# Seven tiles' last-table rows: 128 single transfers by SyncE in place of one gather by GpSimd

**Trace summary.** How to read it: one execution, slowest core, us unless ns; L and a number is a source line. 1 busy time by engine, 2 the same in 40 slices (tenths; PEclk the granted TensorE clock), 3 DMA queues, 4 the chain that set the end, 5 groups by cost and what they waited for, 6 DMA issues and landing times.

```text
span 569.4 us, 8684 instructions
## 1 busy us (share of the span) xinstructions
PE 523.2 (92%) x3192; PEld 443.2 (78%) x3192; DVE 265.7 (47%) x522; ACT 229.1 (40%) x504; POOL 402.6 (71%) x423
## 2 busy tenths in 40 slices
PE   1997789999999999999898999999898989989896
PEld 0785678888888889888787878788787869778785
DVE  3985764445353535344342535244343534344442
ACT  4464573524352535352432425343342425334241
POOL 6777777777777777777777777777777777777200
PEclk9998899999999999999998999999999999999999
DMA  7754743333333333333333333333333334333100
GB/s 175 221 154 87 187 94 52 54 54 51 56 50 52 54 51 53 52 52 53 52 55 51 51 53 53 54 53 51 53 53 52 52 53 52 53 52 55 24 1 1
DMA packets 16926, 36.67 MB, mean 64 GB/s; under 512 B 7792, under 2 KB 8048, under 8 KB 16912
## 3 DMA queue, kind: packets, MB, share of 16 engines
q0 software_dynamic: 13312, 27.29, 29.8%
q1 hardware_dynamic: 3504, 9.20, 5.5%
q10 hardware_dynamic: 96, 0.00, 0.0%
HBM read 36.46 MB, written 0.01 MB: 64 GB/s over the span
## 4 chain that ended last, share of the span: by engine, by line
PE 52%; POOL 27%; issue 10%; DMA 4%; DVE 3%; ACT 2%; SPq 1%; ACTq 0%; DVEq 0%
POOL ring L354 27%; PE banks L770 17%; PE banks L711 13%; PE banks L635 7%; PE banks L746 4%; PE turned L645 4%; PE banks L720 3%; DMA ring<-tables,rows 3%; PE banks L751 2%; PE banks L729 1%; DMA staged<-bot_w 1%; DVE h L563 1%; SPq L316 0%; DVE w_top L521 0%; ACT vecs L413 0%
## 5 line engine op out<-in xcount | busy, mean ns | idle before, releaser
L354 POOL DMA_INDIRECT ring<-tables,rows x416 | 401.5, 965 | 128.3 <-issue 123.4
L770 PE MATMUL banks<-w_top,z 128*128 128x512 f32 x768 | 196.7, 402 | 3.1 <-DVE w_top L521 1.6
L770 PEld LDWEIGHTS banks<-w_top,z 128*128 128x128 f32 x768 | 139.3, 189 | 33.4 <-ACT z L450 3.7
L711 PEld LDWEIGHTS banks<-vecs 128*123 128x123 f32 x1024 | 115.5, 191 | 5.1 <-issue 4.1
L711 PE MATMUL banks<-vecs 128*123 128x104 f32 x1024 | 117.3, 273 | 1.8 <-ACT vecs L413 1.3
L384 ACT ACTIVATE vecs<-turned 128x512 f32<-128x512 f32 (+1 forms) x56 | 56.5, 1010 | 114.1 <-PE turned L645 113.9
L588 DVE COPY dots<-banks 32x208 f32<-32x208 f32 (+1 forms) x128 | 67.6, 528 | 74.1 <-PE banks L711 72.9
L431 ACT ACTIVATE dots<-banks 32x208 f32<-32x208 f32 x128 | 67.9, 531 | 75.1 <-PE banks L711 74.3
L527 DVE COPY vecs<-turned 128x512 f32<-128x512 f32 (+1 forms) x56 | 56.0, 1001 | 53.6 <-PE turned L645 53.3
L645 PE MATMUL turned<-ident,ring 128*128 128x128 f32 x416 | 64.2, 276 | 16.7 <-DMA ring<-tables,rows 16.6
L645 PEld LDWEIGHTS turned<-ident,ring 128*128 128x128 f32 x416 | 49.4, 142 | 28.3 <-issue 12.4
(11 more groups left out here) (60 smaller groups left out, 357.3 us busy)
## 6 DMA issues: line engine op xcount, KB each, us to landing
ring<-tables,rows POOLq DMA_INDIRECT x416, 3.3
staged<-top_w SPq DMA_DIRECT2D x12, 512.0 KB, 4.2
staged<-dense SPq DMA_DIRECT2D x6, 128.0 KB, 4.8
staged<-bot_w SPq DMA_DIRECT2D x1, 512.0 KB, 6.6
b_rows<-top_b SPq DMA_DIRECT2D x1, 512.0 KB, 6.0
w_rows<-top_w SPq DMA_DIRECT2D x1, 512.0 KB, 6.9
staged<-bot_w SPq DMA_DIRECT2D x3, 64.0 KB, 2.2
rows<-indices SPq DMA_DIRECT2D x1, 182.0 KB, 2.6
```

The source lines that it names most:

```text
L354: nc.gpsimd.indirect_dma_start(out=ring[:, f, :], out_offset=None, in_=table_rows, in_offset=bass.IndirectOffsetOnAxis(ap=rows[:, k, f:f + ...
L711: last = nc.tensor.matmul(dot_banks[n][0:DOT_ROWS, g // 4, g % 4 * P:g % 4 * P + 4 * TABLES], group.rearrange("p q f -> p (q f)")[:, 0:DOT ...
L770: last = nc.tensor.matmul(C[:, c, :], z0[:, zs, k, :], w_top1[:, ws, k, outputs(c)], start=at == 0, stop=at == len(products) - 1)
```

**Old kernel.**

- time, median of 3 runs (lowest to highest): 572.75 us (570.13 to 573.59)
- the profiled execution's own time: 571.18 us
- its span: 569.4 us
- PE busy: 523.2 us (92% of the span)
- POOL busy, as the profile counts it: 402.6 us (71%)
- ring<-tables,rows on POOL (L354): 416 gathers, 401.5 us busy, mean 965 ns; 123.4 us of idle time before them is "issue"
- median from a gather's issue to its landing: 3.3 us
- PE, wait before the transposes for a gather: 16.6 us
- share of the chain that ended last: PE 52%, POOL 27%, issue 10%, DMA 4%

**Reference program.**

```python
x = relu(dense @ bot_w0.T + bot_b0); x = relu(x @ bot_w1.T + bot_b1); x = relu(x @ bot_w2.T + bot_b2)
ly = vmap(lambda W, idx: W[idx])(emb_W, lS_i)      # (26, 2048, 128): row lS_i[t, b] of table t
T = concatenate([x[:, None, :], transpose(ly, (1, 0, 2))], axis=1)     # (2048, 27, 128)
Z = einsum('bid,bjd->bij', T, T)                   # kept where i > j
R = concatenate([x, Z[:, LI, LJ]], axis=1)         # (2048, 479)
z = relu(R @ top_w0.T + top_b0); z = relu(z @ top_w1.T + top_b1)
p = sigmoid(z @ top_w2.T + top_b2)
```

**Patch.** For tiles 3, 5, ..., 15 (seven tiles) GpSimd leaves out the gather of the last table. Before that, SyncE writes these tiles' row numbers, which lie one to a partition, to a list in DRAM and reads them back into one partition. It then loads them 32 at a time into registers and issues, for each sample, one transfer of one row of 512 B from the address in the register to that sample's partition of a new tile `spare`. It starts on the next of the seven tiles when all transfers of the one before have landed and its last unit has been transposed. TensorE takes the last table from `spare` in these tiles, and its waits count accordingly.

```diff
 NU = len(UNITS)
 NT = BATCH // P
 
+BY_ROW = TABLES - 1
+FIRST_BY_ROW = 3
+TILES_BY_ROW = (NT - FIRST_BY_ROW + 1) // 2
+AT_ONCE = 32
+
 COL_B1, COL_B2, COL_LAST = 0, M2, M2 + 1
 COLUMNS = COL_LAST + 1
 STAGED = 1024
@@ -165,6 +170,9 @@
         ring = sb("ring", [P, TABLES, D], F32)
         vecs = sb("vecs", [P, GROUPS, 4, PITCH], F32)
         dots = sb("dots", [P, TABLES, PITCH], F32)
+        spare = sb("spare", [P, D], F32)
+        row_list = sb("row_list", [1, TILES_BY_ROW * P], I32)
+        row_lists = nc.dram_tensor("row_lists", (TILES_BY_ROW, P), I32, kind="Internal").ap()
         w_top0 = sb("w_top0", [P, 2, 4, TOP], F32R)
         x_all = sb("x_all", [P, BATCH], F32)
         x = sb("x", [P, 2, P], F32R)
@@ -199,6 +207,8 @@
         rows_step = sem("rows_step")
         gathered = [sem(f"gathered{u}") for u in range(NU)]
         turns = sem("turns")
+        lists_out, list_in = sem("lists_out"), sem("list_in")
+        rows_by_sp = sem("rows_by_sp")
         act_kept, dve_kept = sem("act_kept"), sem("dve_kept")
         x_kept = sem("x_kept")
         x_high, x_low = sem("x_high"), sem("x_low")
@@ -326,6 +336,25 @@
                     for row, values in ((b1_rows, top_b1), (w2_rows, top_w2)):
                         sp.dma_start(row[:, :, :].rearrange("p a n -> p (a n)"),
                                      values.to_broadcast([P, TOP])).then_inc(rows_in, 16)
+
+            sp.wait_ge(rows_step, 8)
+            sp.dma_start(row_lists.rearrange("t p -> p t"), rows[:, FIRST_BY_ROW::2, BY_ROW],
+                         allow_slow_non_contiguous=True).then_inc(lists_out, 16)
+            sp.wait_ge(lists_out, 16)
+            sp.dma_start(row_list[:, :], row_lists.rearrange("(o t) p -> o (t p)", o=1)).then_inc(list_in, 16)
+            sp.wait_ge(list_in, 16)
+            numbers = [sp.alloc_register(f"row_number{n}") for n in range(AT_ONCE)]
+            for t in range(TILES_BY_ROW):
+                if t > 0:
+
+                    sp.wait_ge(rows_by_sp, 16 * P * t)
+                    sp.wait_ge(turns, (FIRST_BY_ROW + 2 * (t - 1)) * NU + NU)
+                for at in range(0, P, AT_ONCE):
+                    sp.load(numbers, row_list[0:1, t * P + at:t * P + at + AT_ONCE])
+                    for n, number in enumerate(numbers):
+                        row = sp.snap(number, min_val=0, max_val=TABLES * ROWS - 1)
+                        sp.dma_start(spare[at + n:at + n + 1, :], table_rows[bass.ds(row, 1), :])\
+                          .then_inc(rows_by_sp, 16)
             sp.wait_ge(probs_made, 1)
             columns_ = 2 * (TILES - 1)
             sp.dma_start(out[:, 0:columns_], probs[:, 0:columns_]).then_inc(sent, 16)
@@ -351,6 +380,8 @@
             def gather_unit(k, u):
                 first, count = UNITS[u]
                 for f in range(first, first + count):
+                    if f == BY_ROW and k in range(FIRST_BY_ROW, NT, 2):
+                        continue
                     nc.gpsimd.indirect_dma_start(
                         out=ring[:, f, :], out_offset=None, in_=table_rows,
                         in_offset=bass.IndirectOffsetOnAxis(ap=rows[:, k, f:f + 1].bitcast(U32), axis=0))\
@@ -640,9 +671,19 @@
                 n = NU * k.half + u
                 if not (k.loop is None and k.number == 0 and u < 2):
                     pe.wait_ge(dve_kept if n % 2 else act_kept, k.turned(n))
-                pe.wait_ge(gathered[u], k.count(16 * UNITS[u][1], 16 * UNITS[u][1]))
-                for c in range(UNITS[u][1]):
-                    last = nc.tensor.transpose(turned[n % 2][:, c, :], ring[:, UNITS[u][0] + c, :], ident[:, :])
+                first, count = UNITS[u]
+                if first + count <= BY_ROW or k.loop is None:
+                    pe.wait_ge(gathered[u], k.count(16 * count, 16 * count))
+                else:
+
+                    pe.wait_ge(gathered[u], k.both(16 * (2 * count - 1), 16 * count * (k.number + 1) - 16 * k.half))
+                    if k.half:
+                        pe.wait_ge(rows_by_sp, k.both(16 * P, 16 * P))
+                for c in range(count):
+                    row_of = ring[:, first + c, :]
+                    if first + c == BY_ROW and k.half and k.loop is not None:
+                        row_of = spare[:, :]
+                    last = nc.tensor.transpose(turned[n % 2][:, c, :], row_of, ident[:, :])
                 last.then_inc(turns, 1)
 
             def parts_of(w, k, cols_):
```

**Predicted.** SyncE's serial loop was to bind the kernel: start at 80 us, plus 7 rounds of 73.4 us, plus 36 us after the last transposes, plus 2 us from span to time, about 632 us, likely between 561 and 720.

**Effect.** The edit cost 1.2% of the run time.

| | before | after |
|---|---|---|
| time, median | 572.58 us (570.13 to 573.59, 5 runs) | 578.46 us (577.62 to 581.08, 5 runs) |
| ratio to before, 95% interval | | 1.012 (1.0098 to 1.0141) |
| the profiled execution's own time | 571.18 us | 581.08 us |
| its span | 569.4 us | 579.1 us |

The change makes the kernel 1.2% slower. The profiled execution of after was the slowest of its five, and that of before lies 1.4 us under its median, so the 9.7 us between the two spans is more than the 5.9 us between the medians.

A forecast was written before the change was run, and what follows sets the result against it.

The forecast's parts named there:

- The mechanism: End of the run: a new serial loop through SyncE, seven rounds of 73.4 us, makes TensorE wait in every second tile.
- GpSimd's saving: GpSimd, last part of the run: seven gathers fewer at 1.25 us each, 8.75 us, giving 564 us if nothing else binds.
- The break-even: SyncE's loop: seven rounds from 80 us to about 533 us allow 64.7 us a round, 0.48 us a row.
- The step that failed: SyncE's cost per row: estimated at 0.55 us, against 0.45 us for a fixed-address issue; with 3 us, 73.4 us a round.
- The start of the loop: SyncE, free of weights at 71.3 us, starts its rounds near 80 us once the list is written and read back.
- The other side: SyncE's issue at most 0.45 us, register work hidden, round about 61 us: GpSimd sets the end, 564 us; faster by over 1%: 0.34.

**Why the prediction was right about the direction and wrong about the size.**

The main cause of the slower time: behind the first of the seven tiles, SyncE's rounds (load row numbers, issue 128 rows, wait for the last to land and be transposed) are the path that sets the end, and a round takes 64.9 us where the kernel before did the same two tiles in 63.7 us. Six rounds make 7.6 us of the 9.7 us between the profiled executions. What fills the round is SyncE's own work, not the transfers: with rows at fixed addresses, so without loads and register work, the kernel took 564.68 us; with one load of 2.1 us in each round moved ahead of the wait for landing and transposes it took 567.77 us. The change as made took 578.46 us, the kernel before about 573 us.

- *The mechanism: a serial loop through SyncE replaces GpSimd's gathers as the limit.* Right. The chain that ended last runs through SyncE for 49% of the span after the change. With all of GpSimd's gathers put back on top, the kernel took 579.26 us against 578.46 us.
- *GpSimd's saving: 7 x 1.25 = 8.75 us, 564 us if nothing else binds.* Right. The last gather starts 8.0 us earlier, and the kernel with rows at fixed addresses, where SyncE's round no longer binds, took 564.68 us.
- *The break-even: 64.7 us a round, 0.48 us a row.* Nearly right, and by chance: it was worked out as seven rounds from 80 us on, while six count, from 153 us on, and both give nearly the same. Measured in the chain before it was 63.7 us; the round is 64.9 us, 0.488 us a row. The kernel is only 1% slower because the round missed by only 1.3 us.
- *The step that failed: 0.55 us a row, reached by adding 0.10 us of register work, loads included and with no row behind it, to a fixed-address issue of 0.45 us.* The row came out at 0.488 us. The round was forecast at 73.4 us and measured at 64.9 us, and 6 x 8.5 = 51 us is nearly the whole distance from the forecast 632 us. Both parts were wrong, in opposite directions. The 0.45 us was the pitch of three issues in a row that write 32 partitions each, 0.42 us an issue; one-row transfers at fixed addresses came every 0.30 us. The register part cost not 0.10 but about 0.19 us a row (0.488 - 0.30): 0.42 - 0.30 = 0.12 us for the register instructions and the gaps around them, and 8.5 us of loads a tile, 0.066 us a row. With the base right and the 0.10 us kept, the same sum would have given 128 x 0.40 + 3 = 54 us a round, far below break-even, and a faster kernel. So that the direction was right is in part luck.
- *The start of the loop near 80 us.* Off by 10 us, since the list's 896 numbers of 4 bytes took 12.7 us to land in DRAM and SyncE's first row went out at 89.6 us. It cost nothing, by luck: I estimate that the last row of the first of the seven tiles landed only 0.6 to 1.2 us before TensorE came to it at about 152.6 us. The sum counted seven rounds; six count, from the transposes of the first of the seven tiles on. With 73.4 us a round the two ways of counting agree by chance (80 + 73.4 = 153.4 us).
- *The other side, 564 us with an issue of at most 0.45 us and its register work hidden.* It did not come about. The issue from a register took 0.22 us, half of what this allowed, but its register work is not hidden: it stands between the issues in the chain.

The Trainium skill's page "Perfetto Trace Analysis", section "DMA Instruction — HWDGE (DVE, Sync)", says that the profile's span of such an issue lasts until all its descriptors are generated and the excess semaphore increments are made. By that an issue with less to describe may be shorter, and the rows agree only in part: 0.42 us for 32 partitions and 0.22 us for one row, but 0.33 us for 128 partitions. The issues of three kinds, in the kernel before, after the change, and with rows at fixed addresses (ns, min/median/max):

```profile
L322 SPq DMA_DIRECT2D staged<-top_w x12: 327/328/347, 10.9 to 71.0; - x12
L356 SPq DMA_DIRECT2D spare<-tables x896: 224/225/312, 89.6 to 540.5; - x180
L355 SPq DMA_DIRECT2D spare<-tables x896: 222/252/480, 87.0 to 500.6; - x180
```

The first writes 128 partitions and is mostly issued behind a wait, the other two write one row. The last shows that one shape has no single price either: without register work between them the same issues took up to 0.48 us. What sets the price of an issue stays open. The term should have been given as a range, not taken from the nearest issue at hand.

Of a lower clock as a cause there is little. TensorE's clock does fall behind the waits after the change; time by windows of PE (window, length, busy (x), granted clock, DMA share, GB/s):

```profile
217.20:220.40 3.20, 3.18 (x9) 0.50 0.35 62
...
537.90:541.90 4.00, 0.64 (x5) 0.93 0.00 1
541.90:545.00 3.10, 3.10 (x10) 0.53 0.01 3
545.00:549.00 4.00, 4.00 (x40) 1.00 0.00 0
```

Behind two of these waits, through which TensorE stood idle for 4.5 and 3.4 us, the granted clock was 0.50 and 0.53 of full speed, near the lower of its two levels, 1.2 GHz; in the last window it was the full 2.4 GHz. In the loop this stretches only the two transposes, 0.70 us against 0.44 us where the load ran ahead of the waits, about 0.26 us of a round; behind the last tile's transposes it stands for at most 0.8 us. That the rounds do not hang on it is seen with all of GpSimd's gathers put back: there the transposes took 0.44 us in the last round and these times in three others (start us, us, what), and six rounds still took 389.6 us, as after the change.

```profile
281.41 0.45 PE turned L684 x2
411.81 0.46 PE turned L684 x2
476.71 0.46 PE turned L684 x2
```

**What to carry to other kernels.**

When work moves to another engine, look for the loop that it closes there, and price one round in full: issues, register instructions, the gaps between them, loads, landing and the consumer. The price of one issue does not carry over to another: here the prices ran from 0.22 us for one row to 0.42 us for 32 partitions, and the forecast that took the nearest one was off by 0.15 us a row in its base. Here the round lay within 2% of break-even (64.9 against 63.7 us), and one load moved ahead of a wait decided the sign: it took the kernel from 1.2% slower to 0.9% faster than before.

**What the runs showed of the hardware.**

- SyncE issued single rows of 512 B from a register address every 0.42 us: 0.225 us the issue (median of 896), 0.044 us and 0.029 us the two register instructions, and the rest gaps of 0.03 to 0.05 us between all of them. At fixed addresses, without the register instructions, 128 rows took 38.5 us, 0.30 us each, though the issues themselves were no shorter (0.252 us, median of 896).
- A load of registers from SBUF took 2.12 us for 32 and 1.23 us for 16 (medians). I estimate from these two 0.056 us a register and 0.34 us fixed. The Trainium skill's page "DMA: Bandwidth & Descriptors", section "Latency and other measured facts", gives a floor of about 600 ns for such a load; no run here loads so few that it would show.
- 896 scattered transfers of 512 B beside GpSimd's gathers left the gathers' spacing at 1.25 us, and their median time from issue to landing at 3.4 us against 3.3 us before.
